# A token-shift mixer rewritten around weight folding and VectorE gates, with four expert result buffers and extra score matmuls

### What does this kernel compute?

```python
xn = layernorm(x)
x = x + attn0(xn) + experts(xn, F=256, relu)       # attn0: sliding window + linear attention, then an MLP
xn = layernorm(x)
x = x + mixer(xn) + experts(xn, F=512, gelu)

def mixer(x):                                       # per sequence, H = 16 heads of 8
    s = roll(x, 1, axis=tokens)                     # token shift
    g, r, k, v = [(m * x + (1 - m) * s) @ W.T + bias for (m, W, bias) in grkv]
    kv  = k * v
    acc = scan over tokens: acc = decay * acc + kv
    rw  = r * (acc + u * kv)
    ln  = (rw - mean_head(rw)) * rsqrt(var_head(rw) + eps)
    return (sigmoid(g) * ln) @ Wo.T + Wo_b

def experts(x, ...):                                # top 2 of 8 by softmax
    return sum over the 2 chosen experts of weight * (act(x @ w1[e]) @ w2[e])
```

### What does the change do?

Four things are done.

- **Mixer.** `m*x + (1-m)*s` times W is computed as x times (W·m) plus s times (W·(1-m)): the two folded weights are made once, and each projection becomes two accumulating matmuls, on xT and on xT one column earlier. Differences and mixed inputs go. xT is doubled; normalization and feature transposes of a batch are made a batch ahead, those of batch 0 inside the MLP. Gates move from GpSimd to VectorE. The running counts are a reduction and an addition on VectorE, with prefix matmuls on TensorE. The router's steps are split and interleaved with the projections.
- **Gathers of layer 0.** 14 instead of 12 of 16 groups are merged during the MLP, the last two within the mixer.
- **Expert layers.** YB has four buffers.
- **Score filler.** In the first and last tile of each group of four, every score bank first gets a bf16 matmul of 512 columns (identity times identity), which the score matmuls then overwrite.

```diff
-        YB = [carve(2, P) for _ in range(2)]
+        YB = [big[2][:, EX * (F0 + C0) + 2 * P * i:...].rearrange("p (a f) -> p a f", a=2) for i in range(4)]
-        MERGED = 3 * NG // 4
+        MERGED = 7 * NG // 8
...
@@ mlp_pe
+            mixer_features(pe, 0)
+            mixer_features(pe, 1)
             down(NG - 1, 1)
@@ mlp_dve
+            for i in range(4):
+                V.scalar_tensor_tensor(out=wB[:, i, :], in0=wsqT[:, i, :], scalar=l1m[:, i:i + 1], in1=wsqT[:, i, :],
+                                       op0=ALU.mult, op1=ALU.subtract).then_inc(S.wfold, 1)
...
             for g in range(NG):
...
+                    if n in (1, 3):
+                        mixer_stats(dve, n // 2)
+                    if n in (8, 9):
+                        mixer_apply(dve, n - 8)
@@ moe_dve
-                dve.wait_ge(S.ys[s // 2 % 2], 16 * (NT // 4 * layer + 2 * k + s // 4) + START)
-                y = YB[s // 2 % 2][:, s % 2, :]
+                dve.wait_ge(S.ys[s // 2], 16 * (NT // XR * layer + k) + START)
+                y = YB[s // 2][:, s % 2, :]
@@ mixer_pool
-            def batch(b, follows, more):
-                n = 2 * b
-                if more:
-                    rstd_of(n + 2)
-                cumulate(pool, 1, b, 29 * b + 25 + START)
-                if more:
-                    rstd_of(n + 3)
-                    differences(b + 1)
-                gate(n, 0)
-                if b in (0, B - 3):
-                    late = MERGED + 2 * (b > 0)
-                    fetch(pool, late)
-                    fetch(pool, late + 1)
-                scatter(pool, 1, b, b % 2, lambda j: YN[b % 2][j // GT][:, j % GT, :])
-                gate(n + 1, 1)
+            for b in range(B):
+                if b == 0:
+                    fetch(pool, MERGED)
+                    fetch(pool, MERGED + 1)
+                if b + 2 < B:
+                    mixer_rstd(pool, b + 2)
+                scatter(pool, 1, b, b % 2, lambda j: YN[b % 4][j // GT][:, j % GT, :])
@@ mixer_dve
+            def gate(n, q):
+                dve.wait_ge(S.rs, n + 2 - q + START)
+                dve.wait_ge(S.cs, n + 1 + START)
+                dve.wait_ge(S.mo, n - 1 + START)
+                V.tensor_tensor(OT[:, q, :], CS[:, q, :], RS[:, q, :], ALU.mult).then_inc(S.ot, 1)
...
+            for b in range(B):
                 n = 2 * b
+                dve.wait_ge(S.logit_turn, b + 1 + START)
+                route_start(dve, S.rt1, S.logits1, ...)
+                if b > 0:
+                    gate(n - 2, 0)
+                    gate(n - 1, 1)
                 project(n, 0)
+                route_sum(dve, S.rt1, S.rt1_exp, b, 1)
+                if b > 0:
+                    add(n - 2, 0)
+                    add(n - 1, 1)
                 centred(n, 0)
+                if b + 1 < B:
+                    mixer_apply(dve, n + 2)
+                    mixer_apply(dve, n + 3)
                 project(n + 1, 1)
+                route_top(dve, S.rt1, b, 1)
+                route_pick(dve, S.rt1, b, 1)
+                count(b)
+                centred(n + 1, 1)
+                route_weights(dve, S.rt1, b, 1)
+                if b == 3:
+                    for late in range(MERGED, NG):
+                        combine(dve, 0, late, gathered(late), late % 4, late // 4 + 1)
+                if b + 2 < B:
+                    mixer_stats(dve, b + 2)
                 dve.wait_ge(S.rank[1], b + 1 + START)
+                destinations(dve, 1, b, psY[:, 0:2 * GT * EX], S.dread)
+                carry(b)
                 dve.wait_ge(S.dread, b + 1 + START)
                 destinations_end(dve, 1, b)
@@ mixer_pe
             def project(n, q):
-                for i in range(2):
-                    for k in range(2):
-                        m = T.matmul(ring[i][:, k, :], wsqT[:, 2 * i + k, :], MX[q][:, 2 * i + k, :], start=True, stop=True)
-                    m.then_inc(S.grkv, 1)
+                now = xT[n // 2 % 2][:, 1 + q * GC:1 + (q + 1) * GC]
+                past = xT[n // 2 % 2][:, q * GC:(q + 1) * GC]
+                for i, free in ((2, S.kk), (3, S.kv), (0, S.sg), (1, S.rw)):
+                    pe.wait_ge(free, n + START)
+                    bank = ring[i // 2][:, i % 2, :]
+                    T.matmul(bank, wsqT[:, i, :], now, start=True, stop=False)
+                    T.matmul(bank, wB[:, i, :], past, start=False, stop=True).then_inc(S.grkv, 1)
...
+            pe.wait_ge(S.wfold, 9 + START)
+            router(0)
+            for b in range(B):
                 n = 2 * b
                 project(n, 0)
+                if b > 0:
                     output(n - 2, 0)
                     output(n - 1, 1)
                 centre(n)
                 project(n + 1, 1)
                 variance(n)
+                if b + 1 < B:
+                    mixer_features(pe, n + 2)
                 centre(n + 1)
+                if b + 1 < B:
+                    mixer_features(pe, n + 3)
                 variance(n + 1)
+                if b + 1 < B:
+                    router(b + 1)
+                ranks(b)
@@ scores
                 bank = abank("s", t, q)
+                if j in (0, GT - 1):
+                    T.matmul(bank.rearrange("p (a c) -> p a c", a=4), identb[:, :], identb[:, :].unsqueeze(1).to_broadcast([P, 4, P]),
+                             start=True, stop=True)
```

More of the change, by code:

```diff
@@ L75, in build @@
         ones_row = sb("ones_row", [1, P])
-        half = sb("half", [P, GT])
+        half = sb("half", [P, 2 * GT])
         iot = sb("iot", [P, EX])
@@ L195, in build @@
         used[0] = 0
[L196 to L199, removed]
+        xT = [carve(L + 4) for _ in range(2)]
+        YN = [[big[3][:, (2 * i + q) * GC:(2 * i + q + 1) * GC].rearrange("p (j f) -> p j f", j=GT) for q in range(2)] for i in range(4)]
         SG = carve(2, GC)
@@ L209, in build @@
         OT = carve(2, GC)
-        GB = [half_[:, i * 2 * GC:(i + 1) * 2 * GC].rearrange("p (k j f) -> p k j f", k=2, j=GT)
-              for half_, i in ((big[2], 0), (big[2], 1), (big[2], 2), (big[2], 3), (big[3], 2), (big[3], 3))]
+        GB = [big[2][:, i * 2 * GC:(i + 1) * 2 * GC].rearrange("p (k j f) -> p k j f", k=2, j=GT) for i in range(4)]
         GL = [big[3][:, i * 2 * GC:(i + 1) * 2 * GC].rearrange("p (k j f) -> p k j f", k=2, j=GT) for i in range(4)]
-        XB = DF.rearrange("p q (a t) -> p (q a) t", t=P)
+        XB = xT[1][:, 0:L].rearrange("p (a t) -> p a t", t=P)
         XTm = [carve(P) for _ in range(2)]
@@ L219, in build @@
         WBD = [carve(GC) for _ in range(4)]
-        YB = [carve(2, P) for _ in range(2)]
+        YB = [big[2][:, EX * (F0 + C0) + 2 * P * i:EX * (F0 + C0) + 2 * P * (i + 1)].rearrange("p (a f) -> p a f", a=2) for i in range(4)]
         def tables_at(place):
@@ L231, in tables_at @@
             return a
-        TB = [tables_at(place) for place in (L + 4 + 12 * GC, used[0])]
-        MERGED = 3 * NG // 4
+        TB = [tables_at(place) for place in (2 * L + 8 + 10 * GC, used[0])]
+        wB = carve(4, D)
+        mv2 = [carve(2 * GT, 2) for _ in range(2)]
+        rstd8 = [carve(2 * GT) for _ in range(2)]
+        tot = carve(EX)
+        MERGED = 7 * NG // 8
+        assert used[0] <= ARENA - 2 * (TILES - GT * MERGED)
         used[0] = ARENA - 2 * (TILES - GT * MERGED)
         LATE = carve(2 * (TILES - GT * MERGED)).bitcast(U32).rearrange("p (k t) -> p k t", k=2)
-        used[0] = L + 4 + 2 * GC
+        used[0] = 2 * L + 8
         fx = [carve(GC) for _ in range(2)]
@@ L297, in build @@
             mix = counter("mix")
-            mixed = counter("mixed")
+            lna = counter("lna")
+            wfold = counter("wfold")
             mo = counter("mo")
@@ L347, in build @@
             dest = [counter("dest0"), counter("dest1")]
-            scat = [[sem("scat00"), sem("scat01")], [sem("scat10"), sem("scat11")]]
+            scat = [[sem(f"scat{i}{j}") for j in range(2 + 2 * i)] for i in range(2)]
             scattered = counter("scattered")
@@ L362, in build @@
             xs = [counter(f"xs{i}") for i in range(8)]
-            ys = [counter("ys0"), counter("ys1")]
+            ys = [counter(f"ys{i}") for i in range(4)]
             xtp = counter("xtp")
@@ L540, in mlp_dve @@
             V = nc.vector
+            for i in range(4):
+                V.scalar_tensor_tensor(out=wB[:, i, :], in0=wsqT[:, i, :], scalar=l1m[:, i:i + 1], in1=wsqT[:, i, :],
+                                       op0=ALU.mult, op1=ALU.subtract).then_inc(S.wfold, 1)
+            dve.wait_ge(S.wfold, 4 + START)
+            for i in range(4):
+                V.tensor_scalar(wsqT[:, i, :], wsqT[:, i, :], l1m[:, i:i + 1], None, ALU.mult).then_inc(S.wfold, 1)
+            V.tensor_scalar(wB, wB, -1.0, None, ALU.mult).then_inc(S.wfold, 1)
             dve.wait_ge(S.xload, 16 * NG + START)
@@ L553, in cumulate @@
             V = nc.gpsimd
-            tiles = (1 + layer) * GT
+            tiles = GT
```

(179 more changed lines are left out.)

139 lines of the change are left out of this document (30 added, 109 removed).

### What did one profiled run look like?

One profiled execution on the slowest core, in us unless ns is written; L12 is line 12 of the kernel. 1 busy time (PEld: TensorE's weight loads), 2 busy tenths in 40 slices (PEclk: granted clock), 3 DMA queues, 4 the chain that ended last, 5 costly groups with the idle time before them and its releaser, 6 DMA issues.

```text
span 2815.9 us, 63108 instructions
## 1 busy us (share of the span) xinstructions
PE 2079.4 (74%) x20590; PEld 1402.2 (50%) x20590; DVE 1303.8 (46%) x4044; ACT 893.7 (32%) x1662; POOL 1575.2 (56%) x2238
## 2 busy tenths in 40 slices
PE   2489999898999999999866679963545455999500
PEld 1245555555555555555555556641323234999500
DVE  2355576667657667566732221253434353222222
ACT  1134344334434434343433342320211121444200
POOL 5545566566656556555544447425444535666576
PEclk9577588889858779777989999975655566999855
DMA  1644444445544445435322234200000101222222
GB/s 41 104 70 73 72 80 79 69 82 90 86 66 81 78 69 91 77 62 87 120 71 74 75 101 112 56 1 29 20 24 16 30 15 47 66 64 65 60 79 75
DMA packets 174060, 187.27 MB, mean 67 GB/s; under 512 B 26507, under 2 KB 151958, under 8 KB 170774
## 3 DMA queue, kind: packets, MB, share of 16 engines
q1 hardware_dynamic: 156950, 149.77, 26.4%
q0 software_dynamic: 16896, 34.64, 5.0%
HBM read 110.39 MB, written 73.40 MB: 65 GB/s over the span
## 4 chain that ended last, share of the span: by engine, by line
PE 53%; POOL 13%; issue 11%; DVE 9%; SPq 6%; DMA 4%; ACT 3%; POOLq 0%; DVEq 0%; ACTq 0%
POOL big L851 5%; PE psA L2178 5%; POOL xs_d L610 4%; PE ring L786 3%; PE psL L2189 3%; PE ring L2117 3%; PE ring L2145 3%; PE psL L2192 3%; PE psA L794 3%; PE ring L2257 2%; SPq L702 2%; PE ring L500 2%; PE ring L2161 2%; SPq L703 2%; PE ring L2137 2%
## 5 line engine op out<-in xcount | busy, mean ns | idle before, releaser
L1644 ACT ACTIVATE arena<-ring 128x512 f32<-128x512 f32 (+1 forms) x512 | 288.3, 570 | 614.4 <-PE psA L2178 491.8
L1881 DVE TENSOR_REDUCE arena<-ring 128x3 f32<-128x480 f32 (+1 forms) x368 | 223.3, 607 | 289.0 <-PE ring L2145 203.5
L1544 POOL TENSOR_SCALAR_AFFINE_SELECT arena<-arena 128x256 f32<-128x256 f32 x224 | 109.4, 488 | 357.8 <-ACT arena L1644 356.0
L851 POOL DMA_INDIRECT big<-ys_d,arena x256 | 243.4, 951 | 99.2 <-issue 91.3
L786 PE MATMUL ring<-arena 128*128 128x128 f32 x1632 | 236.2, 281 | 78.6 <-DVE arena L826 78.6
L786 PEld LDWEIGHTS ring<-arena 128*128 128x128 f32 x1632 | 206.4, 194 | 93.4 <-DVE arena L826 73.5
L746 POOL COPY arena<-big 128x258 f32 (+1 forms) x272 | 138.1, 508 | 166.6 <-ACT arena L814 48.0
L1887 DVE TENSOR_TENSOR arena<-ring,tri 128x512 f32<-128x512 f32 x256 | 175.1, 684 | 64.6 <-PE ring L2161 64.5
L2178 PE MATMUL psA<-arena,VA 128*9 128x128 f32 x3840 | 186.6, 312 | 5.3 <-issue 4.9
L751 POOL COPY arena<-big 128x384 f32 (+1 forms) x272 | 152.3, 560 | 62.5 <-DVE arena L833 32.9
L1181 PE MATMUL psT<-wsqT,arena 128*128 128x128 f32 x128 | 41.7, 420 | 190.6 <-POOL arena L943 190.6
(11 more groups left out here) (339 smaller groups left out, 5003.1 us busy)
## 6 DMA issues: line engine op xcount, KB each, us to landing
part_d<-arena SPq DMA_DIRECT2D x64, 384.0 KB, 3.3
big<-part_d SPq DMA_DIRECT2D x154, 128.0 KB
arena<-xs_d SPq DMA_DIRECT2D x272, 64.0 KB, 1.8
ys_d<-arena SPq DMA_DIRECT2D x136, 128.0 KB, 1.9
X<-part_d SPq DMA_DIRECT2D x70, 128.0 KB
big<-part_d SPq DMA_DIRECT2D x22, 384.0 KB
arena<-in_L_attn_x_dram SPq DMA_DIRECT2D x32, 256.0 KB, 22.0
big<-part_d SPq DMA_DIRECT2D x22, 256.0 KB
```

The costliest lines, as they stand in the source:

```text
L851: nc.gpsimd.indirect_dma_start(out=dst[:, k, j, :], out_offset=None, in_=ys_d[layer][:, :], in_offset=bass.IndirectOffsetOnAxis(ap=rows[:, ...
L1644: V.activation(PB[q % 4].rearrange("p a b c -> p (a b c)")[:, 0:n], src[:, 0:n], ACT.Exp, scale=RSQ)\
L1881: V.tensor_reduce(mmax[:, j, hs[0]:hs[-1] + 1], src.rearrange("p (h u) -> p h u", u=w), AX_X, ALU.max)\
```

### What were the times without the change?

| what | value |
|---|---|
| median of 3 runs (lowest to highest) | 2838.44 us (2800.96 to 2842.57) |
| profiled execution, its own time | 2817.73 us |
| its span in the profile | 2815.9 us |
| mean granted TensorE clock | 0.781 |
| busy share of PE / PEld / DVE / ACT / POOL | 74% / 50% / 46% / 32% / 56% |
| the chain that ended last: PE / POOL / issue / DVE / SPq / DMA / ACT | 53% / 13% / 11% / 9% / 6% / 4% / 3% |

### What was predicted before the run?

The prediction took the mixer's ring through GpSimd as the main bound, with store waits in expert layer 0 and TensorE in attention; 2838 - 215 - 35 - 30 = 2558 us, stated as 2555 us, range 2465 to 2635 us.

### Did it help?

New time over old: 0.8965, so faster.

The kernel after takes 2527.76 us (median; 2510.08 to 2553.51) against 2819.7 us for the kernel before in the same comparison: ratio 0.8965, 95% interval 0.882 to 0.911. The ratio compares undisturbed runs alone. The profiled execution after took 2553.51 us, the longest of the four. What varies between profiles of one kernel is attention; the stages behind it repeat to within a few us and carry the explanation. In a second profile of the same kernel, an execution of 2516.81 us, expert layer 0, the stage of MLP and mixer, and expert layer 1 took 239.1, 423.1 and 280.2 us, against 238.9, 423.3 and 280.2 us in this one.

A forecast was written before the change was run, and what follows sets the result against it.

The forecast's parts named there:

- The ring through GpSimd: Mixer: second gate waits behind 16 scatter issues, 20.2 us, before output, addition, routing, counts and next scatter; batch repeats every 58.0 us.
- no engine was busy for half of a batch: Mixer: in a batch repeating every 58.0 us, no engine is busy for half of that time.
- The mixer's term: Mixer: 200 us from eight batches plus about 30 us, less some 15 us given back: minus 215 us.
- 33 us a batch: Mixer: estimated batch time after the change, with a scatter floor of about 20 us and waits left between engines.
- 15 us given back for doubled TensorE work at low clock: Mixer: TensorE's projections double, and at low clock this takes back some 15 us of the saving.
- the 200 us less 15 us: Mixer: eight shorter batches save 200 us; doubled TensorE work at low clock gives some 15 us back.
- The 30 us for features made ahead and fewer late gathers: Mixer: features made ahead and two late gathers fewer save about 30 us more.
- Expert layer 0's 35 us: Expert layer 0: four buffers end VectorE's 138.1 us wait for stores; weight copies and matmuls follow close, so 35 us saved.
- The 30 us of the score filler: Attention: 256 added matmuls save 30 us, with some 60 us of doubt either way.
- The premise that the filler holds the clock up: Attention: if the added matmuls hold TensorE's clock up, they pay for themselves.
- the forecast's slowest case: Attention and mixer: filler costs 1 us each, 256 us, and mixer saves only 100 us: about 2960 us; slower given 0.02.

### Why was the prediction right, and where its terms were not?

The time was forecast as 2555 us within 2465 to 2635 us; 2527.76 us was measured, against 2819.7 us for the kernel before. In a second timing the same kernel took 2650.31 us against 2825.42 us: 175 us less, and outside that range. **The main cause is the mixer**: the stage from the MLP's first load to expert layer 1's first load fell from 683.0 to 423.3 us, 259.7 of the 291.9 us between the medians.

- **The ring through GpSimd was read rightly.** The forecast said that the second gate of a batch waited behind 16 scatter issues in GpSimd's queue, and that scatter, gate, output, addition, routing and counts closed a ring. With nothing but the two gates moved to VectorE the old kernel took 2686.42 us (ratio 0.954, 0.9449 to 0.9631), its stage was 144.0 us shorter, and a batch of 58.0 us took about 38 us. One premise was a little off: it said that no engine was busy for half of a batch, and TensorE was busy for 53% of the time.
- **The mixer's term was too small: 215 us forecast, 260 us measured.** The step that failed is "33 us a batch", made of a floor of about 20 us of scatter issues and of waits between engines, with 15 us given back for doubled TensorE work at low clock. The new mixer is bound by TensorE and not by waits: it was busy for 53% of the time at a granted clock of 0.62 before, and is busy all the time at 0.93 now. The doubled projections lead the chain (56% of it), but most of them run at 2.4 GHz and not at 1.2 GHz: one of their instructions took 0.83 us in the mean before and takes 0.65 us now. From the router's matmul of one batch to that of the next, the batches took 23.3 to 30.0 us, 28.1 us in the mean. So the 200 us less 15 us came as about 211 us: 187 us between the routers and 24 us behind the last one. The 30 us for features made ahead and fewer late gathers came as about 49 us: 11 us ahead of the first router, and 38 us for the two batches with late gathers, which took 78.0 and 76.5 instead of 58.0 us before; after, no batch stands out so.
- **The other 116 us of the stage** (260 less the 144 of the gates) are shared by weight folding, counts on VectorE, features made ahead and earlier gathers. No run parts them. Set against the kernel with the gates alone and split at the routers' matmuls, 11 us lie ahead of the first batch and 107 us in the batches, of which the two late gathers are about 38 us; at the end 3 us are given back.
- **Expert layer 0's 35 us did not come.** The forecast took VectorE's 138.1 us of waits for stores as the limit, with "weight copies and matmuls" close behind. That is the step that failed: it looked at the engine that waited, and not at the queue that had to do the work. Four buffers alone gave ratio 1.000 (0.9942 to 1.0058). VectorE's wait for stores vanished, TensorE's wait for loads took its place, and the stage stayed at 237 to 240 us, because SyncE's queue needs 3.46 us for two table reads, two loads and a store, 235 us for the layer's 68 pairs of tiles. With four buffers and the stores issued by ScalarE, layer 0 fell from 239.1 to 199.4 us. The Trainium skill (Perfetto Trace Analysis, section DMA Optimizations) says that balancing DMAs over the engines that can issue them (sync, scalar, GpSimd) may help where descriptor generation is the bottleneck, that is, where the issuing engine looks busy and not the transfer; this pair of runs agrees, with 39.7 us.
- **The 30 us of the score filler (the 256 extra matmuls in attention) are not shown.** What is left of the medians' difference beside the mixer is 32 us; as the expert layers kept their lengths, it falls to attention, and it is near that size. But the kernel with the filler spread from 2510.08 to 2671.02 us, and without it the new kernel has a ratio, 0.911 (0.9045 to 0.9174), whose interval overlaps that of 0.8965 (0.882 to 0.911). The premise that the filler holds the clock up fits all profiles (a granted clock in attention of 0.74 to 0.78 without it, 0.80 to 0.85 with it); that it pays for itself does not follow, since attention ended as early as 1399 us and as late as 1528 us with it, and between 1432 and 1491 us without it. The matmuls took 0.46 us each, 117 us in all, and not the 1 us each of the forecast's slowest case.

That the total came out near is luck: two errors, 45 us too little for the mixer and 35 us too much for layer 0, nearly cancelled, so that 280 us forecast stood against 291.9 us measured. A further 18 us of the miss is the base: the forecast started from 2838 us, and the kernel before took 2819.7 us in the comparison.

### What carries over to other kernels?

Where one in-order queue holds both a long run of DMA issues and a small operation that others wait for, move the small operation: two products of about 1.3 us in each of eight batches, on the wrong queue, cost 144 us here. Before adding buffers against a wait, add up what the queue behind that wait must do in a period; if it is full, the wait only changes its name. The chain of the kernel before had that queue at its head, while the table of waits named the stores. When work moves to TensorE, take its price from rows at the clock that a busy TensorE is granted, and not from rows of a stage in which it sat idle half the time.

### What was not expected of the hardware?

- A loop of four tiles on ScalarE held a table load of 1283 ns in every turn, though only one function ran in it: 18 of them in 150 us of expert layer 1. With the loop rewritten, its first turn unrolled, there were none, and the layer took 262.5 instead of 280.2 us; the result stores had moved to another queue in the same edit, so how much of it the table loads made is not shown. The Trainium skill (ScalarE: Activation LUTs, section What ACT_TABLE_LOAD costs) gives about 1283 ns for the load, and the trace agrees.
- Doubling TensorE's projections came with a granted clock of 0.93 where it had been 0.62: a projection matmul of 512 columns (two instructions in the trace) took 1.02 us through most of the new batch.
- The kernel after took from 2510 to 2671 us in ten executions; without the score matmuls it took 2567.03 to 2651.76 us in eight, and the kernel before 2799.54 to 2887.44 us. The wider spread goes with them; why is open.
